# First layer's weights folded with the attention vectors: from VectorE in its own stage to TensorE in the preparation's stage

**Profile.** The page is one execution under the profiler, slowest core; times in us unless marked ns, Lnnn a source line. Parts: engine busy times, 40 slices in busy tenths (PEclk is TensorE's granted clock), DMA queues, the critical chain, the costliest instruction groups (busy, mean ns, idle before and its releaser), DMA issues. The chain is left out here.

```text
span 2808.9 us, 33100 instructions
## 1 busy us (share of the span) xinstructions
PE 2235.1 (80%) x7361; PEld 1112.2 (40%) x7362; DVE 2032.1 (72%) x4001; ACT 1478.9 (53%) x3808; POOL 1439.8 (51%) x1266
## 2 busy tenths in 40 slices
PE   1987647899996997849888963996599945699988
PEld 1744436644442443323333421332334314344445
DVE  6898875276666617966776992556599969799976
ACT  0137864488881004536653533663366635688854
POOL 0000000277771568987776996774377720577700
PEclk9979988999998999979999986998699975799999
DMA  2000040300003112338773335775111231577710
GB/s 103 23 1 1 1 152 10 106 3 3 3 3 138 32 33 66 127 134 276 209 260 94 134 138 187 211 211 139 14 46 44 47 121 53 159 208 204 199 42 26
DMA packets 128566, 278.03 MB, mean 99 GB/s; under 512 B 33761, under 2 KB 36598, under 8 KB 128442
## 3 DMA queue, kind: packets, MB, share of 16 engines
q0 software_dynamic: 62480, 150.74, 20.4%
q1 hardware_dynamic: 65962, 125.83, 12.5%
HBM read 208.77 MB, written 67.34 MB: 98 GB/s over the span
## 5 line engine op out<-in xcount | busy, mean ns | idle before, releaser
L1647 PE MATMUL ps<-rows,stage 128*128 128x512 f32 x704 | 350.4, 619 | 135.0 <-DMA rows<-rel_table,ix_src 122.0
L157 POOL DMA_INDIRECT recA<-rec_blk,pos_blk x170 | 417.9, 2459 | 72.6 <-issue 41.5
L1580 POOL DMA_INDIRECT rows<-rel_table,ix_src x352 | 344.1, 978 | 120.8 <-PE ps L1647 55.0
L1629 DVE TENSOR_TENSOR region<-region,ps 128x512 f32 x352 | 241.9, 687 | 135.1 <-PE ps L1647 105.4
L1483 POOL DMA_INDIRECT rows<-xt_table,ib x208 | 201.3, 968 | 206.9 <-ACT ib L1451 143.0
L2107 PE MATMUL ps<-region,own 128*128 128x512 f32 x640 | 284.4, 604 | 0.0
L1972 PE MATMUL ps<-region,rows 128*128 128x512 f32 x640 | 276.3, 593 | 0.0
L157 POOL DMA_INDIRECT recC<-rec_blk,pos_blk x170 | 226.2, 1331 | 72.6 <-issue 42.5
L1647 PEld LDWEIGHTS ps<-rows,stage 128*128 128x128 f32 x704 | 119.1, 192 | 363.1 <-issue 239.9
L1356 DVE TENSOR_REDUCE rows<-ps 128x8 f32<-128x1024 f32 x208 | 241.9, 1219 | 23.5 <-PE ps L1409 20.2
L1460 ACT ACTIVATE stage<-rows,region 128x64 f32<-128x64 f32 x832 | 220.4, 336 | 45.0 <-DMA rows<-xt_table,ib 32.4
(11 more groups left out here) (368 smaller groups left out, 4212.1 us busy)
## 6 DMA issues: line engine op xcount, KB each, us to landing
rel_table<-region SPq DMA_DIRECT2D x20, 1024.0 KB, 4.4
rel_table<-rows SPq DMA_DIRECT2D x20, 1024.0 KB, 4.0
xt_table<-stage SPq DMA_DIRECT2D x40, 256.0 KB, 2.1
region<-xt_table SPq DMA_DIRECT2D x10, 1024.0 KB, 13.7
region<-in_w SPq DMA_DIRECT2D x9, 1024.0 KB, 20.3
region<-in_spline_wT SPq DMA_DIRECT2D x8, 1024.0 KB, 7.7
region<-in_basis SPq DMA_DIRECT2D x8, 1024.0 KB, 8.7
count_table<-region SPq DMA_DIRECT2D x10, 640.0 KB, 2.9
```

Of the source, the lines that this page charges most:

```text
L157: pool.indirect_dma_start(out=self.table, out_offset=bass.IndirectOffsetOnAxis(ap=m.pos_blk[:, u, j:j + 1], axis=0), in_=m.rec_blk[:, u, j ...
L1580: pool.indirect_dma_start(out=m.rows[:, c % G, :], out_offset=None, in_=table, in_offset=bass.IndirectOffsetOnAxis(ap=index[:, c:c + 1], a ...
L1629: v.tensor_tensor(acc, acc, m.ps[:, 2 * s, :], op=ALU.add).then_inc(added, 1)
L1647: pe.matmul(m.ps[:, 2 * s, :], onehot[:, c % HOT, :], m.rows[:, g, :], start=True, stop=True).then_inc(summed, 1)
```

**Starting point.**

| | before |
|---|---|
| median of 3 runs | 2813.4 us (2799.6 to 2819.87) |
| the profiled execution's own time | 2810.68 us |
| its span in the profile | 2808.9 us |
| busy in the span: TensorE (PE), VectorE (DVE) | 2235.1 us (80%), 2032.1 us (72%) |
| busy in the span: ScalarE (ACT), GpSimd (POOL) | 1478.9 us (53%), 1439.8 us (51%) |
| mean granted clock of TensorE | 0.916 of full speed |

**Reference program.**

```python
h = relu(layernorm(x))
HW = h @ W                      # 1250x512 @ 512x512
s = HW @ a[:512, 0]
t = HW @ a[512:, 0]
e = leaky_relu(s[row] + t[col], negative_slope=0.2)
...                             # softmax over each row's edges
agg = segment_sum(att[:, None] * h[col], row, num_segments=1250)
...                             # a spline network on agg, then three more layers
```

**Patch.**

`prepare` also loads `W`, as it is, and `a` as 8 rows of 128. TensorE turns the 16 blocks of `W` and the 8 rows of `a` ahead of `bucket_ends`, ScalarE copies them from PSUM, TensorE multiplies them after `bucket_ends`, and ScalarE copies the 512 x 2 result into `fold0`. `fold_attention` and its two transfers go. The transfers of the edges still come first in the queue, then `W` and `a`, then `x`.

```diff
--- before.py
+++ after.py
@@ -172,7 +172,7 @@
         sp.wait_ge(self.sorted_in, 16)
 
 
-def prepare(m, nc):
+def prepare(m, nc, fold):
 
 
     ks = ExitStack()
@@ -210,6 +210,13 @@
         ind = m.region[0:EP, 0:NBA * EC]
         cum = m.region[0:EP, NBA * EC:2 * NBA * EC]
         mapw = m.region[0:1, 0:NCA * NBA]
+
+        part = lambda n, size=KC * D: m.region[:, T * AW + n * KC * D:T * AW + n * KC * D + size]
+        w0 = part(5).rearrange("p (k d) -> p k d", k=KC)
+        w0_turned = part(6).rearrange("p (c n) -> p c n", c=KC)
+        term_rows = part(7, P)[0:2 * KC, :]
+        terms = part(8, 2 * KC)
+        weights_in, turned, kept, folded, fold_set = (sem(n) for n in ("weights_in", "w0_turned", "w0_kept", "folded", "fold_set"))
 
         def bucket_ends(pe, turn, o):
 
@@ -276,6 +283,8 @@
                 for f, a in enumerate((m.src, m.dst, m.type4, m.type8)):
                     sp.dma_start(ints[:, f, :], a.rearrange("(p c) -> p c", p=EP)).then_inc(loaded, 16)
                 sp.dma_start(w_in[:, :], m.weight.rearrange("(p c) -> p c", p=EP)).then_inc(loaded, 16)
+                sp.dma_start(w0, m.w0.rearrange("(k p) d -> p k d", p=P)).then_inc(weights_in, 16)
+                sp.dma_start(term_rows, m.a0.rearrange("(q p) a -> q (p a)", p=P)).then_inc(weights_in, 16)
                 full = m.x_in[0:(T - 1) * P, :].rearrange("(t p) d -> p t d", p=P)
                 sp.wait_ge(made, 1)
                 sp.dma_start(m.x[:, 0:(T - 1) * D].rearrange("p (t d) -> p t d", d=D), full).then_inc(x_in, 16)
@@ -309,7 +318,29 @@
             @block.tensor
             def _(pe):
                 pe.wait_ge(made, 9)
+                pe.wait_ge(weights_in, 32)
+                for c in range(KC):
+                    for k in range(KC):
+                        last = pe.transpose(m.ps[:, c, k * P:(k + 1) * P], w0[:, k, c * P:(c + 1) * P], m.ident[:, :])
+                    last.then_inc(turned, 1)
+                pe.transpose(m.ps[:, 7, 0:2 * KC], term_rows, m.ident[0:2 * KC, 0:2 * KC]).then_inc(turned, 1)
                 bucket_ends(pe, 0, 2)
+                pe.wait_ge(kept, KC + 1)
+                for k in range(KC):
+                    for c in range(KC):
+                        last = pe.matmul(m.ps[:, 6, 2 * k:2 * k + 2], w0_turned[:, c, k * P:(k + 1) * P], terms.rearrange("p (a c) -> p c a", a=2)[:, c, :],
+                                         start=c == 0, stop=c == KC - 1)
+                last.then_inc(folded, 1)
+
+            @block.scalar
+            def _(a):
+                for c in range(KC):
+                    a.wait_ge(turned, c + 1)
+                    a.activation(w0_turned[:, c, :], m.ps[:, c, :], ACT.Copy).then_inc(kept, 1)
+                a.wait_ge(turned, KC + 1)
+                a.activation(terms, m.ps[:, 7, 0:2 * KC], ACT.Copy).then_inc(kept, 1)
+                a.wait_ge(folded, 1)
+                a.activation(fold.rearrange("p k a -> p (k a)"), m.ps[:, 6, 0:2 * KC], ACT.Copy).then_inc(fold_set, 1)
 
             @block.vector
             def _(v):
@@ -1698,33 +1729,6 @@
                             AX.X, ALU.add).then_inc(self.dve, 1)
 
 
-def fold_attention(m, nc, name, loads, folds):
-
-
-    ks = ExitStack()
-    with ks:
-        sem = lambda n: semaphore(m, nc, f"{name}_{n}")
-        loaded, dve = sem("loaded"), sem("dve")
-        with nc.Block() as block:
-
-            @block.sync
-            def _(sp):
-                for dst, src in loads:
-                    sp.dma_start(dst, src).then_inc(loaded, 16)
-
-            @block.vector
-            def _(v):
-                ch = Chain(v, dve)
-                if loads:
-                    v.wait_ge(loaded, 16 * len(loads))
-                for w, row, groups, out in folds:
-                    prod = m.scratch.rearrange("p (k d) -> p k d", k=KC)
-                    ch.link(v.tensor_tensor(prod, w, row.unsqueeze(1).broadcast_to([P, KC, D]), op=ALU.mult))
-                    for k in range(KC):
-                        ch.link(v.tensor_reduce(out[:, k, :], prod[:, k, :].rearrange("p (g c) -> p g c", g=groups),
-                                                AX.X, ALU.add))
-
-
 def attention_table(m, nc, name, buckets, target, best, out_sb, own=None, loads=()):
 
 
@@ -2333,7 +2337,8 @@
         m.counting, m.blank16 = for_layer_0("counting", [P, NP], F16), for_layer_0("blank16", [P, D], F16)
         m.place_chunk, m.place_lane, m.packed = (
             for_layer_0(n, [EP, EC]) for n in ("place_chunk", "place_lane", "packed"))
-        prepare(m, nc)
+        fold0 = for_layer_0("fold0", [P, KC, 2])
+        prepare(m, nc, fold0[:, :, :])
 
         laneA = lambda c: m.ra[:, bass.ds(c, 1), A_LANE]
         weights_at = lambda o, n=KC * D: m.region[:, T * AW + o * KC * D:T * AW + o * KC * D + n]
@@ -2344,15 +2349,8 @@
         scatter_a = Scatter(m, nc, "scatterA", m.recA)
         with ExitStack() as layer:
             sl = lambda n, s, d=F32: layer.enter_context(nc.sbuf_tensor(n, s, d))
-            fold = sl("fold0", [P, KC, 2])
             st = sl("st", [P, T * 2])
-            att = weights_at(1, 2 * D)
-            fold_attention(m, nc, "fold0",
-                           [(cube(weights_at(0)), m.w0.rearrange("(k p) d -> p k d", p=P)),
-                            (att, m.a0.rearrange("d a -> a d").broadcast_to([P, 2 * D]))],
-                           [(cube(weights_at(0)), att[:, j * D:(j + 1) * D], 1, fold[:, :, j:j + 1]) for j in range(2)])
-
-            project(m, nc, "p0", h_table=m.h_table, small=(fold[:, :, :], st[:, :]))
+            project(m, nc, "p0", h_table=m.h_table, small=(fold0[:, :, :], st[:, :]))
             sorted_lane, sorted_src = sl("sorted_lane", [P, NCB]), sl("sorted_src", [P, NCB])
             s_row, t_row = m.region[:, 0:NP], m.region[:, NP:2 * NP]
             sort_records(m, nc, sorted_lane, sorted_src, st, s_row, t_row)
```

**Forecast.** Where the change acts, VectorE's serial work was taken to set the end, with TensorE nearly idle. Removing the folding stage saves 18.2 us and the additions cost 0: 2813.4 - 18.2 = 2795 us, range 2780 to 2811.

**Effect.** Faster: a run takes 0.76% less time than it did.

| | before | after |
|---|---|---|
| median of 14 runs each | 2812.02 us (2796.9 to 2819.87) | 2791.24 us (2774.98 to 2803.19) |
| ratio after/before | | 0.9924, 95% interval 0.9902 to 0.9945 |
| span of the profiled execution | 2808.9 us | 2789.7 us (its own time 2791.41) |
| start of the normalisation's statistics | 54.16 us | 35.91 us |
| mean granted clock of TensorE | 0.916 | 0.916 |

The ratio is a gain of 0.0076 x 2812 = 21 us, with an interval of 15 to 28 us. The forecast was 2795 us, 0.65% less.

What follows compares the result with a forecast made beforehand.

Steps and rivals of the forecast that it cites:

- The removed stage: Between preparation and normalisation's statistics: folding leaves the path, statistics start at 35.96 us instead of 54.16, 18.2 us earlier.
- The parts of the stage: In the folding stage VectorE waits 7.81 us for two loads, then multiplies and reduces until 53.63 us.
- The price of the additions, put at 0: In the preparation: transposes about 4.5 us, products 6.9 us ending near 27 us, hidden beside VectorE's chain, 0 on the path.
- 3 to 6 us of delay: In the preparation: the additions cost at worst 3 to 6 us on the path if W's load lands late.
- Everything behind starts earlier and runs as before: Behind the folding: all work starts 18 us earlier and runs as before, giving 2795 us, 0.65% less.
- The clock: Over TensorE's 2235 busy us: mean granted clock could fall by 0.01 from 0.916, adding 24 us; slower by over 1% 0.05.
- The range: For the whole kernel: 2780 to 2811 us, set wider than the sum's doubt because runs before spread over 20 us.

Runs made afterwards that it cites:

- the first comparison: The changed kernel against the kernel before, 14 runs each: 2791.24 us against 2812.02, ratio 0.9924 (0.9902 to 0.9945).
- the second comparison: The changed kernel against the kernel before on one further chip, 12 runs each, beside one without folding: 2799.84 us against 2812.53, ratio 0.9949 (0.9923 to 0.9974).

**Why the prediction was right.**

The prediction was 2795 us, by taking 18.2 us of folding off the path and adding nothing. It held: 2791 us lies in its range of 2780 to 2811, the change is under 1%, and the 18.2 us lie inside the measured gain of 21 us (15 to 28).

The main cause of the measured gain is that the folding stage stood alone on the path: from the end of the preparation to the start of the normalisation's statistics, the first work of the projection, 18.73 us passed in the profile before, with no other work done. After the change that gap is 0.92 us, the folding being done in engines that were idle while VectorE worked out the edges' positions. The statistics start at 35.91 us instead of 54.16, 18.25 us earlier.

**The removed stage.** The prediction priced it at 18.2 us, by taking VectorE's next start from 54.16 to the preparation's end of 35.43 plus 0.53 us of entry. Measured 18.25. That it agrees to 0.05 us is luck, as two terms were each off and cancel: the entry into the projection took 0.92 us, as it did in the kernel without any folding, and not the 0.53 seen behind the folding stage; and the preparation ended 0.44 us earlier. The latter goes with VectorE's read of the edges' weights, which came 0.38 us earlier than before, and at 7.70 to 9.58 us in the kernels profiled; why is not known.

**The parts of the stage.** Both halves of its price, the wait for transfers and VectorE's work, had to go. With the transfers hidden in the preparation and VectorE's folding left in its stage, the statistics started 6.74 us earlier and the time fell by 0.19% (0.05 to 0.34). With TensorE folding in a stage of its own, transfers included, the gap between preparation and statistics was 15.69 us, 3 us shorter than with VectorE, of which 1.3 are the engine's and 1.8 a smaller load of `a`; the time fell by 0.11% with an interval that includes none at all. So the place in the preparation makes most of the gain, and the engine matters because TensorE is idle there. Whether ScalarE or GpSimd, idle there too, would have done as well wasn't tried.

**The price of the additions, put at 0.** Shown: with the folding left out whole (no loads of W and `a`, and zeros for the folded matrix), the statistics started at 35.73 us, 0.18 us from the changed kernel; on one chip both gained about the same (ratios 0.9950 and 0.9949, each known to 0.25%). The prediction's sizes, taken from the same instructions in the projection, were close: 4.5 us for turning W and `a` (3.65 and 0.27 measured), 6.9 us of products (6.96 measured), an end near 27 us (26.2) and some 8 us to spare (8.6). The prediction allowed for 3 to 6 us of delay to the preparation's own small products, should W land late. It didn't come: the turning began at 10.59 us, 7.9 us after the issue of W's transfer, and was over at 14.44 us; the small products began at 18.38, when VectorE's data were there. The Trainium skill, "DMA: Bandwidth & Descriptors", section "Measured", has 6.15 us as the time that the DMA engines are busy with a transfer of 1 MB to the on-chip memory, issued from GpSimd. The trace comes close, though its span is another one: W's megabyte, issued by the sync engine, took 6.1 us from issue to landing in the kernel before.

**Everything behind starts earlier and runs as before.** It did up to the gathers of the third layer: the changed kernel led by 18.2 us where the kernel before stood at 548.0 us, and by 18.1 at 1267.0. From there the lead wanders, 16.8 to 19.3 us in the profiled execution. The gains of the changed kernel in two comparisons, 21 us (15 to 28) and, on one further chip, 14 us (7 to 22), both hold 18.2 in their intervals; that a smaller part is won or lost further on isn't excluded by them.

**The clock.** As the strongest way to a slower kernel the prediction named a mean granted clock lower by 0.01, priced at 24 us over all of TensorE's busy time. The mean clock was 0.916 in both profiled executions. But such lower means did come: 0.902 to 0.908 in 9 of the 26 runs of the changed kernel, while the kernel before showed no less than 0.913 in the 48 runs whose clock is on record. They didn't cost the 24 us. In the first comparison the four runs at 0.903 to 0.906 took 2792 us on average and the ten others 2788; in the second the five at 0.902 to 0.908 took 2794 and the seven others 2797. The profiled execution of the second comparison, with a mean of 0.908, shows what the lower mean is: its rows say 0.50 from about 17 to 75 us, where those of the first say 1.00, and the instructions there take equally long (the projection's products 339 and 338 ns, its transposes 429 in both). Those 58 us at 0.50 in place of 1.00 make up 0.01 of the mean. So in this execution the lower mean is a difference of the record and not of speed; the eight other runs with a low mean have no trace.

**The range.** It was 31 us wide, for a term that was met to 0.1 us in the timeline. The need for it was in the runs: the changed program took 2774.98 to 2803.19 us, and the second gather of its third layer alone waited 72.4 us for rows in one execution and 53.0 in another, on another chip.

**What to carry to other kernels.**

A stage in which one engine works and the others wait is priced by the gap that it makes between the stages beside it, read from the timeline, and not by the busy time of its instructions: here 18.7 us against 10.3 us of VectorE's work. Work that depends on inputs alone can go into an earlier stage where another engine idles. Check that its transfers and each engine's part of it are done before the stage's last instruction; here they were, with 8.6 us to spare, and the price was 0, though in a stage of its own that engine was only 1.3 us faster than VectorE. A change of 0.7%, in a kernel whose runs spread over 1%, is best shown by the lead in the timeline, and by many runs beside it.

**What the runs showed of the hardware that was not expected.**

**Gathered rows.** The wait of the third layer's second gather for its indirect transfers differed by 19 us between two executions of one program on two chips (72.4 and 53.0 us), with TensorE's work the same to 0.2 us. What sets it wasn't tried.

**TensorE's clock at the start.** The 32 products of two columns took 6.96 us in the preparation and 4.68 in a stage of their own. In the view of one line (minimum/median/maximum ns), in the preparation:

```profile
L331 PE MATMUL ps<-region x32: 352/352/353, 19.2 to 25.9; 128*128 128x2 f32 x32
```

In a stage of their own, all of them and those from 49.8 us on:

```profile
L378 PE MATMUL ps<-region x32: 251/251/354, 47.2 to 51.5; 128*128 128x2 f32 x32
...
L378 PE MATMUL ps<-region x9: 353/353/354, 49.8 to 51.5; 128*128 128x2 f32 x9
```

Two stretches of the latter (us, busy by engine, granted clock, DMA share, GB/s):

```profile
48.00:49.00 1.00, 1.00 (x12) 1.00 (x11) 0.00 (x0) 0.00 (x0) 0.00 (x0) 1.00 0.00 0
50.00:51.00 1.00, 1.00 (x6) 1.00 (x6) 0.00 (x0) 0.00 (x0) 0.00 (x0) 0.50 0.00 0
```

And one of the products in the preparation, in two executions of the same program, the second of them on the other chip:

```profile
20.00:25.00 5.00, 5.00 (x25) 5.00 (x25) 4.73 (x9) 0.00 (x0) 0.00 (x0) 1.00 0.01 2
...
20.00:25.00 5.00, 5.00 (x25) 5.00 (x24) 4.73 (x9) 0.00 (x0) 0.00 (x0) 0.50 0.01 5
```

In the second execution the products' durations are those of the first:

```profile
L331 PE MATMUL ps<-region x32: 353/353/353, 19.3 to 25.9; 128*128 128x2 f32 x32
```

In a stage of their own most products take 251 ns, while the row says 1.00, full clock, 2.4 GHz. The nine from 49.8 us on, where it says 0.50, 1.2 GHz, take 353 ns. In the preparation all 32 take 352 or 353 ns in both executions, although one row says 1.00 and the other 0.50. So a 1.00 early in a trace, before any fall of the clock is shown, isn't proof of full speed; the duration of a known instruction tells. What TensorE did before also differs: in a stage of their own it had been turning W until 0.59 us before the products; in the preparation it had been idle for 3.94 us and had then run four small matmuls. The Trainium skill, "TensorE: Matmul & The Clock Gate", section "What's actually happening", says that the slow level is the default and that activity releases it; the two kernels agree, with 352 ns behind the idle stretch and 251 ns right behind the turning. It costs the changed kernel nothing, as the products have 8.6 us to spare.
